# Four-layer graph network on one core: which rounds ScalarE fetches gathered rows for, in how many pieces, and with how many landing buffers

## What was changed

ScalarE's rounds follow a cycle of three instead of two: of each three rounds after the opening, GpSimd gathers the last-but-one column in the first, ScalarE fetches it for the second and the third. The 128 rows come over three chunks (44, 44 and 40 rows) instead of four of 32, so each chunk of a cycle has a piece. There are two landing buffers and two lists of row starts, so a fetch into one need not wait for the other's laying. In edges 3 a chunk's piece is cut into 24 rows before the sums are copied out and 20 (or 16) behind. SyncE's loop takes the same cycle. SyncE's own column and edges 2 stay as they are.

```diff
+SCALAR_HELPS = (0, 1, 3)
+CYCLE = 3
+SLOTS = ((0, 44), (44, 88), (88, P))
...
-        if self.scalar_step:
-            self.scalar_rows_now = self.sb("scalar_rows", [P, wide])
-            self.scalar_in, self.laid, self.other_in = self.sem("scalar_in"), self.sem("laid"), self.sem("other_in")
-            self.at_scalar, self.at_scalar_in = self.sb("at_scalar", [1, P], U32), self.sem("at_scalar_in")
+        if self.scalar_helps:
+            self.scalar_rows_now = [self.sb(f"scalar_rows{u}", [P, wide]) for u in (0, 1)]
+            self.scalar_in = [self.sem(f"scalar_in{u}") for u in (0, 1)]
+            self.laid, self.other_in = self.sem("laid"), self.sem("other_in")
+            self.at_scalar = [self.sb(f"at_scalar{u}", [1, P], U32) for u in (0, 1)]
+            self.at_scalar_in = [self.sem(f"at_scalar_in{u}") for u in (0, 1)]
             self.scalar_passed = self.sem("scalar_passed")
...
+            if self.scalar_helps:
+                first = self.opening
+                cycles, rest = divmod(self.rounds - 1 - first, CYCLE)
+                assert rest in (0, 2)
+                whole = cycles if rest else cycles - 1
+                with e.Fori(0, whole) as k:
+                    turn(k * CYCLE + first, True, True, at(k, 16, 16 * (first + 1)))
+                    turn(k * CYCLE + (first + 1), True, True)
+                    turn(k * CYCLE + (first + 2), True, True)
+                for i in range(first + CYCLE * whole, self.rounds - 1):
+                    turn(i, True, i < self.rounds - 2, None if self.by_scalar(i) else 16 * (first + 1 + whole))
...
     def by_scalar(self, i):
 
-        first = self.opening + self.scalar_step - 1
-        return self.scalar_step > 0 and i in range(first, self.rounds - 1, self.scalar_step)
+        return self.scalar_helps and i in range(self.opening, self.rounds - 1) and (i - self.opening) % CYCLE > 0
...
-    def lay_rows(self, e, i, n, more):
-
-        hold(e, self.scalar_in, at(n, 16 * P, 0), self.scalar_passed)
+    def lay_rows(self, e, i, u, landed, more):
+
+        hold(e, self.scalar_in[u], landed, self.scalar_passed)
         if more:
-            self.load_numbers(e, i + self.scalar_step, 1, self.at_scalar, self.at_scalar_in)
+            self.load_numbers(e, i + CYCLE, 1, self.at_scalar[u], self.at_scalar_in[u])
         hold(e, self.rows_free[1], at(i, 1, 1), self.scalar_passed)
-        e.dma_start(self.gather_into(self.buffer(i, 1)[0], J - 2), self.scalar_rows_now[:, :]).then_inc(self.laid, 16)
-
-    def fetch_rows(self, e, rows, ready=None):
+        e.dma_start(self.gather_into(self.buffer(i, 1)[0], J - 2), self.scalar_rows_now[u][:, :]).then_inc(self.laid, 16)
+
+    def fetch_rows(self, e, u, rows, ready=None):
 
         if ready is not None:
-            i, n, laid = ready
-            if laid:
-                hold(e, self.laid, at(i, 16, 16), self.scalar_passed)
-            hold(e, self.at_scalar_in, at(n, 16, 16), self.scalar_passed)
-        self.fetch(e, rows, self.at_scalar, self.scalar_rows_now, self.scalar_in)
+            numbers_in, laid = ready
+            if laid is not None:
+                hold(e, self.laid, laid, self.scalar_passed)
+            hold(e, self.at_scalar_in[u], numbers_in, self.scalar_passed)
+        self.fetch(e, slice(*rows), self.at_scalar[u], self.scalar_rows_now[u], self.scalar_in[u])
 
     def scalar_rounds(self, e, both):
 
-        if not self.scalar_step:
+        if not self.scalar_helps:
             with e.Fori(0, self.rounds - 1) as i:
                 both(i)
             return
-        half, whole = P // 2, P
-        self.load_numbers(e, self.opening + self.scalar_step - 1, 1, self.at_scalar, self.at_scalar_in)
-        for i in range(self.opening - 1):
+        first = self.opening - 1
+        count = [len(range(first + 2 + u, self.rounds - 1, CYCLE)) for u in (0, 1)]
+        cycles = count[0]
+        for u in (0, 1):
+            self.load_numbers(e, first + 2 + u, 1, self.at_scalar[u], self.at_scalar_in[u])
+        for i in range(first):
             both(i, tell=16 * (i + 1))
-        first = self.opening - 1
-        if self.scalar_step == 1:
-            both(first, tell=16 * (first + 1),
-                 rows=(slice(0, half), slice(half, whole)), ready=(first, 0, False))
-            with e.Fori(first + 1, self.rounds - 2) as i:
-                both(i, lay=(i, i - first, True),
-                     rows=(slice(0, half), slice(half, whole)), ready=(i, i - first, True))
-            both(self.rounds - 2, lay=(self.rounds - 2, self.rounds - 2 - first, False))
-            return
-        quarter = P // 4
-
-        def two(i, k, tells, lays):
-            both(i, lay=(i, k, True) if lays else None, tell=None if lays else 16 * (first + 1),
-                 rows=(slice(0, quarter), slice(quarter, half)), ready=(i, k, lays))
-            both(i + 1, tell=tells, rows=(slice(half, half + quarter), slice(half + quarter, whole)))
-
-        pairs = (self.rounds - 2 - first) // 2
-        assert first + 2 * pairs == self.rounds - 2
-        two(first, 0, 16 * (first + 2), False)
-        with e.Fori(1, pairs) as k:
-            two(k * 2 + first, k, at(k, 16, 16 * (first + 2)), True)
-        both(self.rounds - 2, lay=(self.rounds - 2, pairs, False))
+
+        def cycle(k, begins=False, ends=False):
+
+            r = k * CYCLE + first
+            laid = (None, None) if begins else (at(r, 16, 0), at(r, 16, 16))
+            ready = [(at(k, 16, 16), laid[u]) for u in (0, 1)]
+            second = not ends or count[1] == cycles
+            both(r, lay=None if begins else (r, 1, at(k, 16 * P, 0), second), tell=16 * (first + 1) if begins else None,
+                 rows=((0, SLOTS[0], ready[0]), (0, SLOTS[1])))
+            both(r + 1, tell=at(k, 16, 16 * (first + 2)),
+                 rows=((0, SLOTS[2]), (1, SLOTS[0], ready[1]) if second else None))
+            both(r + 2, lay=(r + 2, 0, at(k, 16 * P, 16 * P), not ends),
+                 rows=((1, SLOTS[1]), (1, SLOTS[2])) if second else None)
+
+        cycle(0, begins=True)
+        with e.Fori(1, cycles - 1) as k:
+            cycle(k)
+        cycle(cycles - 1, ends=True)
+        if count[1] == cycles:
+            both(self.rounds - 2, lay=(self.rounds - 2, 1, 16 * P * cycles, False))
...
+            def both(i, lay=None, tell=None, rows=None):
                 if lay:
                     ph.lay_rows(e, *lay)
                 for b in (0, 1):
                     ph.exponentials(e, i, b, decay)
                     turn_k(i, 1 - b, b + 1)
                     ph.lay_out(e, i, b)
-                    if rows:
-                        ph.fetch_rows(e, rows[b], None if b else ready)
+                    if rows and rows[b]:
+                        ph.fetch_rows(e, *rows[b])
...
+                        u, (begin, end), *ready = rows[b]
+                        ph.fetch_rows(e, u, (begin, begin + 24), *ready)
                     ph.lay_out(e, i, b)
-                    if rows:
-                        ph.fetch_rows(e, slice(half, rows[b].stop))
+                    if rows and rows[b]:
+                        ph.fetch_rows(e, u, (begin + 24, end))
```

More of the change, by code:

```diff
@@ L36 @@
 SYNC_HELPS = (0, 1, 2, 3)
-SCALAR_HELPS = ()
-SCALAR_HELPS_SECOND = (0, 1, 3)
+SCALAR_HELPS = (0, 1, 3)
+CYCLE = 3
+SLOTS = ((0, 44), (44, 88), (88, P))
 BATCH = 32
@@ L734, in __init__ @@
         self.sync_helps = layer in SYNC_HELPS
-        self.scalar_step = 1 if layer in SCALAR_HELPS else 2 if layer in SCALAR_HELPS_SECOND else 0
-        self.taken_off = 16 * (self.sync_helps + (self.scalar_step > 0))
+        self.scalar_helps = layer in SCALAR_HELPS
+        self.taken_off = 16 * (self.sync_helps + self.scalar_helps)
         wide = p.gather_width[layer]
@@ L822, in sync @@
             for i in range(self.opening):
[L823 to L831, removed]
+                turn(i, False, i == self.opening - 1, 16 * (i + 1) if self.scalar_helps else None)
+            if self.scalar_helps:
[9 more added lines that the diff above has]
+                    turn(i, True, i < self.rounds - 2, None if self.by_scalar(i) else 16 * (first + 1 + whole))
             else:
@@ L974, in gpsimd @@
                     last_alone = aside and self.sync_helps and j == J - 1
-                    other_alone = aside and self.scalar_step > 0 and j == J - 2
+                    other_alone = aside and self.scalar_helps and j == J - 2
                     if J * n + j < done or (last_alone and self.by_sync(i)) or (other_alone and self.by_scalar(i)):
@@ L1016, in wait_part @@
             e.wait_ge(self.placed, at(i, 16, 16))
-        if b and placed and self.scalar_step:
+        if b and placed and self.scalar_helps:
             e.wait_ge(self.laid, at(i, 16, 16))
@@ L1384, in _ @@
             turn_k(0, 0, 0)
-            def both(i, lay=None, tell=None, rows=None, ready=None):
+            def both(i, lay=None, tell=None, rows=None):
                 if lay:
@@ L1835, in both @@
```

(10 more changed lines are left out.)

## The computation

```python
    # layer 0, its edge part
            scores = jnp.einsum('ehd,ehd->eh', q[edge_src], k[edge_dst]) / np.sqrt(D).astype(np.float32)
            smax = jax.ops.segment_max(scores, edge_dst, num_segments=N)
...
            ex = jnp.exp(scores - smax[edge_dst])
            denom = jax.ops.segment_sum(ex, edge_dst, num_segments=N)
            sa = ex / denom[edge_dst]
            agg = jax.ops.segment_sum(sa[:, :, None] * v[edge_src], edge_dst, num_segments=N)
    # layer 1: the same form, from (atom[src] + bond) @ W; layer 2: from h[src] and edge features
    # layer 3
        combined = jnp.concatenate([node_features[src], edge_features], axis=-1)
        msg = jnp.zeros((combined.shape[0], msg_w2.shape[-1]), combined.dtype)
        for l in range(msg_w1.shape[0]):
            h = jax.nn.relu(combined @ msg_w1[l] + msg_b1[l])
            msg = msg + (h @ msg_w2[l] + msg_b2[l])
        agg = jax.ops.segment_sum(msg, dst, num_segments=n_nodes)
    # all
    x = _layernorm(x + _L0_gnn_ref(x, src, dst, ...))
    x = _layernorm(x + _L1_gnn_ref(x, edge_attr_64, ..., src, dst))
    x = _layernorm(x + _L2_gnn_ref(x, edge_attr_64, edge_attr_64_n2, edge_attr_64_n3, src, dst, ...))
    x = _layernorm(x + _L3_gnn_ref(x, edge_attr_32, ..., src, dst))
```

## Where the time went without the edit

| what | value |
|---|---|
| time, median of 3 runs | 8806.45 us (8806.1 to 8808.39) |
| the profiled execution's own time | 8804.41 us |
| span of the profiled execution | 8802.7 us |
| GpSimd (POOL) busy | 6460.0 us, 73% |
| VectorE (DVE) busy | 4896.6 us, 56% |
| ScalarE (ACT) busy | 3150.7 us, 36% |
| row gathers of edges 0, 1, 2, 3 inside the loops (L980) | 1443, 1468, 1481, 1468, each 944 ns busy |
| one-row transfers by ScalarE in edges 0, 1, 3 | 1536, 1664, 1664 |
| DMA engines' mean share in 7700 to 8100 us (edges 3) | 0.39 |

### One profiled run, no edit

One profiled execution on the slowest core, in us unless ns is written; L12 is line 12 of the kernel. 1 busy time (PEld: TensorE's weight loads), 2 busy tenths in 40 slices (PEclk: granted clock), 3 DMA queues, 4 the chain that ended last, 5 costly groups with the idle time before them and its releaser, 6 DMA issues. The chain is left out here.

```text
span 8802.7 us, 92772 instructions
## 1 busy us (share of the span) xinstructions
PE 2183.2 (25%) x11897; PEld 1716.1 (19%) x11897; DVE 4896.6 (56%) x6150; ACT 3150.7 (36%) x3827; POOL 6460.0 (73%) x6837
## 2 busy tenths in 40 slices
PE   3000000000200000000046666666654222222224
PEld 1000000000200000000026666666652010110104
DVE  5356565666747777777744454544555333333335
ACT  0122223232512222222225555555544333333433
POOL 6777777777677777777757777777765777777776
PEclk6555555555555555555568888888877566565666
DMA  9233333333123333333323444444432343434342
GB/s 368 78 114 114 114 114 112 116 110 119 35 80 105 118 105 117 106 114 110 107 82 124 141 133 133 141 129 145 128 88 77 122 126 119 129 119 130 119 129 83
DMA packets 418677, 1046.48 MB, mean 119 GB/s; under 512 B 198728, under 2 KB 226186, under 8 KB 403516
## 3 DMA queue, kind: packets, MB, share of 16 engines
q1 hardware_dynamic: 177136, 680.51, 21.0%
q0 software_dynamic: 219488, 334.23, 16.2%
q10 hardware_dynamic: 21612, 27.96, 0.9%
HBM read 633.14 MB, written 401.95 MB: 118 GB/s over the span
## 5 line engine op out<-in xcount | busy, mean ns | idle before, releaser
L980 POOL DMA_INDIRECT se<-x_table,edge_ix x1481 | 1398.6, 944 | 451.5 <-issue 451.5
L980 POOL DMA_INDIRECT g<-x_table,edge_ix x1468 | 1386.2, 944 | 447.6 <-issue 446.4
L980 POOL DMA_INDIRECT hidden<-hidden_table,edge_ix x1468 | 1386.1, 944 | 447.7 <-issue 445.9
L980 POOL DMA_INDIRECT qv<-qv_table,edge_ix x1443 | 1362.7, 944 | 439.9 <-issue 438.1
L1141 ACT ACTIVATE edge_sums<-edge_val 128x1904 f32<-128x1904 f32 (+3 forms) x220 | 1115.9, 5072 | 459.4 <-DVEq L1877 459.4
L1131 DVE TENSOR_TENSOR_SCAN edge_val<-edge_bank,edge_val 128x464 f32<-128x464 f32 (+1 forms) x715 | 687.5, 1032 | 459.4 <-ACT edge_val L1828 453.0
L1820 PE MATMUL edge_e_ps<-w_nodes,edge_ea_t 128*128 128x512 f32 x784 | 474.3, 771 | 1421.8 <-DVEq L1871 1390.1
L1084 ACT ACTIVATE edge_bank<-edge_weight_arg 128x112 f32<-128x112 f32 (+3 forms) x169 | 38.6, 228 | 2029.5 <-DVE edge_decay_arg L1075 1938.5
L1725 DVE TENSOR_TENSOR edge_product<-mk_ps,edge_q_now 128x256 f32<-128x256 f32 x391 | 166.0, 425 | 857.4 <-ACT edge_msg L1660 853.5
L1828 ACT ACTIVATE edge_val<-hidden 128x3584 f32<-128x3584 f32 x55 | 348.3, 6333 | 741.1 <-DVEq L1871 423.2
L1870 DVE TENSOR_TENSOR hidden<-hidden,edge_e_ps 128x3584 f32<-128x3584 f32 x55 | 213.8, 3888 | 699.9 <-DMA hidden<-hidden_table,edge_ix 452.9
(11 more groups left out here) (443 smaller groups left out, 8382.0 us busy)
## 6 DMA issues: line engine op xcount, KB each, us to landing
edge_sync_rows<-x_table SPq DMA_DIRECT2D x6656, 0.2 KB
sums<-edge_sums SPq DMA_DIRECT2D x56, 1848.0 KB, 6.7
sums<-edge_sums SPq DMA_DIRECT2D x55, 1792.0 KB
sums<-edge_sums SPq DMA_DIRECT2D x56, 1008.0 KB, 4.1
edge_sync_rows<-hidden_table SPq DMA_DIRECT2D x3328, 0.5 KB
sums<-edge_sums SPq DMA_DIRECT2D x55, 924.0 KB
edge_k<-k_edges SPq DMA_DIRECT2D x56, 896.0 KB
edge_bond<-in_edge_attr SPq DMA_DIRECT2D x56, 896.0 KB
```

What stands on the lines that cost most here:

```text
L980: e.indirect_dma_start(self.gather_into(u, j), None, self.gather_from, bass.IndirectOffsetOnAxis(ap=now[:, j:j + 1], axis=0))\
```

## Forecast, written ahead of the run

GpSimd was taken to set the pace in edges 0, 1 and 3; twelve fewer gathers at 1.25 us give 15 us, of which edges 3 keeps its 5 us mostly, so 13 us: 8793 us, range 8788 to 8814 us.

## Measured

Change in run time: +0.41%.

The changed kernel took 8843.62 us (median; 8841.4 to 8845.26) against 8807.42 us beside it: 0.41% slower, ratio 1.0041 with a 95% interval of 1.003 to 1.0052. The forecast was 8793 us with an upper bound of 8814 us.

The account below looks back on a forecast made before the run.

Parts of the forecast that it names:

- twelve gathers: Edges 0, 1 and 3: four fewer GpSimd gathers each, at 1.25 us, save 15 us, 5 us in each stage.
- edges 0 and 1 have room: ScalarE spends 1938.5 us there waiting for the scores before the exponentials, so it can take the added rows.
- the added rows: ScalarE fetches 256 rows in three rounds in place of 192; in edges 3 they cost 0.32 us a row.
- ScalarE's three rounds: Edges 3: three rounds of ScalarE take 203 to 208 us, against 204 us for 163 GpSimd gathers.
- counter-case: ScalarE becomes the limit of edges 3, 4 us in each of nearly nine cycles; the kernel ends at 8822 us.
- Its own terms: Edges 3, ScalarE: a chunk takes 33.4 us at most, a lighter one less; laying the column adds 6.4 us.
- The way to the other side: ScalarE limits edges 3, costing some 25 us after slack, against 10 us gained elsewhere; 8822 us.
- a lag of some ten us: Edges 3: the two buffers of gathered rows absorb this lag, so its 5 us come mostly, not wholly.

## Review

### Why the prediction was wrong

**The saving was sized rightly.** The forecast took twelve gathers off GpSimd at 1.25 us each, 15 us. With the stalls taken away, in two ways, that is what came: 8792.85 us against 8806.59 us when ScalarE fetched 96 of the column's 128 rows and left the rest out, and 8805.69 us against 8821.06 us (15.4 us) when all 128 were fetched and the arrival of GpSimd's column was passed on by SyncE in edges 0 and 3.

**The main cause of the 36 us is a late report, not missing time.** In the round of each cycle whose last-but-one column GpSimd gathers, ScalarE passes the column's arrival on to VectorE, behind its piece of row transfers. With the longer pieces (44, 44 and 40 rows for 32) that report came later. VectorE stood before rows that had landed (in a cycle of edges 0 it waited 19.37 us for the report, and by GpSimd's gathers the rows had been there for about 19 us), the buffer came back late, and GpSimd, the pacing engine, stopped: 31.0 us in edges 0 and 35.3 us in edges 3, against 1.8 us in each before. Moving only that report to SyncE, and no transfer, brought edges 0 from 1820.4 to 1797.3 us and edges 3 from 1855.4 to 1828.5 us.

**The step that failed: "edges 0 and 1 have room", and with it that the longer pieces cost nothing but ScalarE's own time.** The forecast priced the added rows by what time ScalarE has over, and put at nothing that they also delay what ScalarE does for others behind them. The room was read from the 1938.5 us that ScalarE spent idle before the exponentials, released by the scores. That number is far from all room. It holds 161.6 us of edges 2, and a transfer's issue does not count as busy, so ScalarE's fetching lies inside it. Two lines of the kernel before show this in edges 0:

```profile
1163.48 11.82 ACTq L869 DMA_DIRECT2D edge_scalar_rows<-qv_table  x32
1180.99 0.27 ACT L1084 ACTIVATE edge_bank<-edge_weight_arg 128x112 f32<-128x112 f32 x1 [20.05 <-DVE edge_decay_arg L1075]
```

Of these 20.05 us, 11.82 us went into 32 row transfers, and 5.7 us were left behind the last. Added up in the same way over the loop of edges 0, some 400 us were left, about 8 us a chunk. For ScalarE's own work that was enough: with all 128 rows fetched and SyncE reporting, some 210 us were still left there, and nothing stalled. What failed was the report. In the kernel before it already came 0.2 to 0.3 us behind the last row transfer in each cycle of edges 0 (0.4 to 0.5 us in edges 3), some 4 us later in edges 0 than SyncE gives it, and that cost nothing: with SyncE reporting, the kernel before took 8804.92 us beside 8806.59 us. The longer piece made VectorE's wait 19.4 to 21.6 us where it had been 15.7 to 16.3 us, and edges 0, thought safe, lost 19.0 us.

Edges 1 kept its gain of 5.8 us: in the changed kernel VectorE waited for ScalarE's report at most 13.1 us there (8.2 us before), and GpSimd 2.7 us in all for buffers. With SyncE as the reporter VectorE waited up to 20.3 us there, GpSimd 25.5 us in all, and edges 1 took 1847.7 us instead of 1826.8 us. So the stage is not immune; its report was only early enough.

**Edges 3: the size of the danger was right, its cause was not.** The forecast put ScalarE's three rounds at 203 to 208 us against GpSimd's 204, and named as its counter-case that ScalarE becomes the limit, 4 us in each cycle and 8822 us in all. (Its own terms at their upper ends, four chunks of 33.4 us, two of 32.1 us and two layings of 6.4 us, add up to 210.6 us and not 208.) The timeline of the changed kernel has a period of 209.5 us.

```profile
7801.48 6.25 ACT L1834 ACTIVATE edge_val<-hidden 128x3584 f32<-128x3584 f32 x1 [10.48 <-issue]
...
7914.32 7.66 ACTq L874 DMA_DIRECT2D edge_scalar_rows<-hidden_table  x24
7922.16 6.57 ACT L1147 ACTIVATE edge_sums<-edge_val 128x3584 f32<-128x3584 f32 x1 [9.70 <-issue]
7930.11 8.23 ACTq L874 DMA_DIRECT2D edge_scalar_rows<-hidden_table  x16
7942.80 6.32 ACT L1834 ACTIVATE edge_val<-hidden 128x3584 f32<-128x3584 f32 x1 [14.06 <-DVEq L1877]
...
8010.94 6.24 ACT L1834 ACTIVATE edge_val<-hidden 128x3584 f32<-128x3584 f32 x1 [10.53 <-issue]
```

The period is 8010.94 - 7801.48. Inside it ScalarE is nearly always at work, but not between 7938.34 us, where its 16 rows end, and 7942.80 us. There VectorE, released by ScalarE's own report, first adds for 3.89 us what ScalarE then turns into values. ScalarE holds VectorE up and then waits for it, 4.5 us in this cycle; each of the seven cycles between 7100 and 8400 us has this wait for VectorE. And 209.5 - 4.5 = 205 us is close to the 163 x 1.25 = 204 us of GpSimd's gathers. GpSimd's 35.3 us of waits are 4 us a cycle, as the counter-case said, but they were not ScalarE's work: with the report made by SyncE that stage ran at 1828.5 us, at GpSimd's pace, with 4.3 us of waits. So ScalarE's work just fits in edges 3, and the report was what broke the fit. GpSimd's 14 waits of up to 0.3 us for ScalarE in that stage say that little room is left.

**The way to the other side was named in one stage only.** The forecast had edges 0 and 1 gain 10 us even in its counter-case. But both edges 0 and edges 3 stalled and lost 19.0 and 22.9 us, and the kernel ended at 8843.62 us, beyond the 8814 us of the range.

**What would have shown it.** The report is an instruction in ScalarE's stream like any other: the code has it behind the row transfers (`tell_other` behind `fetch_rows`). The Trainium skill, in "PSUM — Partial Sum Buffer", section "Engine vs sequencer instructions", says that the queues of ScalarE, VectorE and GpSimd are strictly first in, first out, and that semaphore operations run on the sequencer. The trace agrees as far as it can: in one cycle of edges 0 of the changed kernel the report released VectorE 0.29 us after the last of 40 row transfers was issued (1194.89 to 1195.18 us), though by GpSimd's gathers its condition had been met since about 1176 us. In every cycle of edges 0 and 3 the report came 0.2 to 0.5 us behind the last transfer, never before it, so ScalarE was not waiting for the column either. The trace of the kernel before shows the same gaps.

What stays open: how late a report may come before GpSimd stops was not measured; the runs have only 15.7 to 16.3 us of waiting in edges 0, which cost nothing, and 19.4 us or more, which did. That the buffers of gathered rows absorb a lag of some ten us, as the forecast took it, no run shows. Open is also whether a shorter piece ahead of the report alone, with the total of rows unchanged, would have saved the change; it was not tried. The share of ScalarE's first lateness that comes from waiting for landed rows before it lays them was not separated from the share of the added issues.

### What to carry to other kernels

When work is added to an engine with idle time, list the semaphores that this engine raises for others, and ask how much later each is raised; an average of idle time does not answer that. Look first whether the idle time before an instruction holds the issue of transfers, which does not count as busy. A report on behalf of a third engine belongs on an engine, and at a place in its program, where it has nothing longer ahead of it; the best place can differ by stage: here SyncE was right in edges 0 and 3 and wrong in edges 1. A stall of the pacing engine shows as the part of its idle time that is not "issue": find its releaser, and follow that back until an engine waits for something which has already happened.

### What the runs showed of the hardware

A one-row transfer with its address from a register cost the issuing engine about a third of a microsecond in edges 0 and 1, whether it moves 512 or 256 bytes: 44 of them took ScalarE 15.71 us in edges 0 (512 bytes) and 15.84 us in edges 1 (256 bytes), 0.36 us each, and 64 took SyncE 23.24 us in edges 1, 0.36 us each. In edges 3 the first piece of a chunk, 24 rows, took 7.6 to 8.3 us (about 0.33 us each), but the second, 16 rows, took 7.3 to 8.3 us as well (about 0.5 us each), and no run shows why. None of ScalarE's reports in edges 0 and 3 came before the end of the transfers that stand ahead of it, so a report that is a single semaphore increment came some 19 us after its rows.
